# Rotated queries of the second attention: turned by the projection, halves swapped by on-chip DMA

**Trace summary.** The page is one execution under the profiler, slowest core; times in us unless marked ns, Lnnn a source line. Parts: engine busy times, 40 slices in busy tenths (PEclk is TensorE's granted clock), DMA queues, the critical chain, the costliest instruction groups (busy, mean ns, idle before and its releaser), DMA issues. The chain is left out here.

```text
span 1283.5 us, 22855 instructions
## 1 busy us (share of the span) xinstructions
PE 1166.3 (91%) x8092; PEld 1026.1 (80%) x8094; DVE 920.8 (72%) x2553; ACT 737.7 (57%) x1825; POOL 530.0 (41%) x725
## 2 busy tenths in 40 slices
PE   4798578999699999969999999999898999999998
PEld 2666357888578878869999999999897788888887
DVE  7899755844567877688898888888897544544544
ACT  2588353333288878656677776777676434334332
POOL 0565241222056455455467575466553222122221
PEclk9899779999789999979999999999999999999999
DMA  8000011221020000114113323112230323333221
GB/s 302 2 1 2 27 45 60 82 74 51 11 79 1 2 1 2 28 31 124 38 38 116 67 46 108 38 38 59 47 79 1 113 109 115 115 115 114 96 107 62
DMA packets 32064, 81.69 MB, mean 64 GB/s; under 512 B 5448, under 2 KB 9160, under 8 KB 30672
## 3 DMA queue, kind: packets, MB, share of 16 engines
q1 hardware_dynamic: 31952, 80.24, 20.3%
HBM read 60.13 MB, written 1.21 MB: 48 GB/s over the span
## 5 line engine op out<-in xcount | busy, mean ns | idle before, releaser
L1058 POOL TENSOR_TENSOR f_w_lo<-f_stage,f_w_hi 128x768 fp32r<-128x768 f32 x49 | 93.3, 1905 | 320.9 <-ACT f_w_hi L1084 320.9
L1714 POOL TENSOR_TENSOR ga_prob<-ga_prob,ga_rinv 128x128 f32<-128x128 f32 (+1 forms) x256 | 121.0, 509 | 112.4 <-DVE ga_rinv L1868 112.4
L1128 ACT ACTIVATE f_act_hi<-bank 128x512 fp32r<-128x512 f32 x98 | 58.7, 599 | 174.4 <-DVE bank L1233 174.4
L84 PE MATMUL bank<-f_h_hi,f_w_hi 128*128 128x512 f32 x392 | 155.1, 396 | 0.0
L85 PE MATMUL bank<-f_h_lo,f_w_hi 128*128 128x512 f32 x392 | 154.5, 394 | 0.0
L86 PE MATMUL bank<-f_h_hi,f_w_lo 128*128 128x512 f32 x392 | 153.9, 393 | 0.0
L1229 DVE TENSOR_TENSOR f_silu_weighted<-bank,f_wb 128x512 f32<-128x512 f32 x96 | 66.3, 690 | 114.9 <-ACT bank L1120 112.5
L1782 ACT ACTIVATE ga_prob<-ga_prob,ga_nmax 128x128 f32<-128x128 f32 (+1 forms) x256 | 113.4, 444 | 20.9 <-DVE ga_nmax L91 20.9
L1721 POOL TENSOR_TENSOR ga_swap<-ga_swap,ga_sin 128x512 f32<-128x512 f32 (+1 forms) x80 | 95.7, 1207 | 47.8 <-DMA ga_swap<-ga_raw 47.4
L84 PE MATMUL bank<-f_w_hi,f_act_hi 128*128 128x256 f32 x392 | 110.9, 283 | 4.8 <-DVE f_act_lo L1235 4.8
L1235 DVE TENSOR_TENSOR f_act_lo<-bank,f_act_hi 128x512 fp32r<-128x512 f32 x98 | 67.7, 691 | 65.1 <-ACT f_act_hi L1128 65.1
(11 more groups left out here) (342 smaller groups left out, 3868.5 us busy)
## 6 DMA issues: line engine op xcount, KB each, us to landing
f_wb<-f_w_rows SPq DMA_DIRECT2D x40, 512.0 KB, 4.2
f_stage<-in_f_weights SPq DMA_DIRECT2D x49, 384.0 KB, 3.0
ga_swap<-ga_raw SPq DMA_DIRECT2D x128, 128.0 KB, 2.3
ga_stage_wo<-in_ga_wo SPq DMA_DIRECT2D x4, 1024.0 KB, 7.5
ga_stage_w<-in_ga_w SPq DMA_DIRECT2D x2, 1408.0 KB, 6.2
ga_stage_w<-in_ga_w SPq DMA_DIRECT2D x2, 1152.0 KB, 5.7
la_wo<-in_la_wo SPq DMA_DIRECT2D x1, 2048.0 KB, 15.7
ga_swap<-ga_raw SPq DMA_DIRECT2D x32, 64.0 KB, 2.0
```

Source lines behind the costliest of these rows:

```text
L84: pe.matmul(out, ah, bh, start=start, stop=False, skip_group_check=True)
L1058: pool.tensor_tensor(w_lo[j][:], stage[j][:], w_hi[j][:].bitcast(F32), ALU.subtract).then_inc(s_lo, 1)
L1128: act.activation(act_hi[c][:], UP[c][:], ACT.Copy).then_inc(s_ahi, 1)
L1714: pool.tensor_tensor(prob[:, h, cols], prob[:, h, cols], rinv[:, h, t:t + 1].broadcast_to([P, cols.stop - cols.start]), ALU.mult).then_inc ...
```

**Starting point.**

| what | value |
|---|---|
| median of 3 runs | 1291.2 us (1288.52 to 1291.81) |
| the profiled execution: its own time, its span | 1285.3 us, 1283.5 us |
| busy, of the span: TensorE, VectorE | 1166.3 us, 920.8 us |
| busy, of the span: ScalarE, GpSimd | 737.7 us, 530.0 us |
| mean granted TensorE clock | 0.965 |

**Task.**

```python
...
def _L1_xattn_ref(q, kv, seg_id, W_kvc, W_dq, W_uq, W_qr, W_uk, W_kr, W_uv, W_o):
    H, HD, KVC, QC, R, LOOKBACK = 16, 128, 64, 96, 64, 8
    def _rope(x, L):   # cos, sin of position times frequency
        ...
        return jnp.concatenate([x1 * cos - x2 * sin, x1 * sin + x2 * cos], axis=-1)
    kv_c, q_c = kv @ W_kvc, q @ W_dq
    q_nope, q_rope = (q_c @ W_uq) ..., _rope((q_c @ W_qr) ..., lq)
    k_nope, v = (kv_c @ W_uk) ..., (kv_c @ W_uv) ...
    k_rope = _rope(kv_c @ W_kr, lk)
    scores = (q_nope . k_nope + q_rope . k_rope) / sqrt(HD + R)
    scores = where((k_ids <= seg_id) & (k_ids >= seg_id - LOOKBACK), scores, -1e30)
    return (softmax(scores) @ v) @ W_o
x = x + quantised_attention(layernorm(x));  x = x + experts_8(layernorm(x))
x = x + _L1_xattn_ref(layernorm(x), ...);   x = x + grouped_attention_and_experts_32(layernorm(x))
```

**Patch.** The projection now puts the 128 numbers of a query on the partitions and the 256 tokens of a batch in the columns, a pair of heads to a bank, so that the turns of the queries are left out. ScalarE copies it into one of two buffers, `raw`, two groups ahead. Two DMAs for each pair of heads move the rotated rows' halves crosswise into `swap`; VectorE multiplies the rows by cosines, GpSimd the swapped rows by sines (over all 128 partitions, of which 64 are zeros), VectorE adds both one group ahead, and the split reads the buffer in SBUF and no longer PSUM. The units of the softmax are taken by pair of heads first and by token half second. The loads for the grouped attention are issued by ScalarE's queue and no longer by SyncE's, and tables of cosines and sines in the new layout are loaded ahead. Two steps that begin the grouped attention move within the last group.

```diff
@@ -2155,55 +2163,64 @@
...
-        q = sb("q", [P, 2, HG, FW])
-        rot_a, rot_b = sb("rot_a", [P, 2, HG, RD]), sb("rot_b", [P, 2, HG, RD])
-        qT_hi, qT_lo = sb("qT_hi", [P, 2, HG, P], F32R), sb("qT_lo", [P, 2, HG, P], F32R)
+        raw, swap = sb("raw", [P, 2, 2, 2, S]), sb("swap", [P, 2, 2, S])
+        qT_hi, qT_lo = sb("qT_hi", [P, 2, 2, S], F32R), sb("qT_lo", [P, 2, 2, S], F32R)
...
+        pair = lambda p: bank[p][:].rearrange("p (h n) -> p h n", h=2)
+        table = lambda v: v[rope, :].unsqueeze(1).broadcast_to([RD, 2, S])
...
         @block.sync
         def _(sp):
-            ahead.sync_load(sp)
+            half = RD // 2
+            for n in range(B * NG):
+                for p in range(2):
+                    sp.wait_ge(s_raw, 2 * n + p + 1)
+                    wait_from_one(sp, s_roped, 2 * n + p - 1)
+                    first, second = slice(KVC, KVC + half), slice(KVC + half, KVC + RD)
+                    sp.dma_start(swap[first, p], raw[second, n % 2, p]).then_inc(s_sw[p], 16)
+                    sp.dma_start(swap[second, p], raw[first, n % 2, p]).then_inc(s_sw[p], 16)
             grouped.sync(sp)
 
         @block.gpsimd
         def _(pool):
-            def rope_sum(n, t):
+            def sines(n, p):
                 if n < B * NG:
-                    pool.wait_ge(s_rot, 6 * n + 3 * t + 3)
-                    pool.tensor_tensor(q[:, t, :, KVC:], rot_a[:, t], rot_b[:, t], ALU.add).then_inc(s_roped, 1)
+                    pool.wait_ge(s_sw[p], 32 * n + 32)
+                    pool.tensor_tensor(swap[:, p], swap[:, p], sinT[:].unsqueeze(1).broadcast_to([P, 2, S]),
+                                       ALU.mult).then_inc(s_sin, 1)
 
             def normalise(n, u):
                 pool.wait_ge(s_inv, 4 * n + u + 1)
                 pool.tensor_tensor(prob[:, u], prob[:, u], rinv[:, u, :].unsqueeze(2).broadcast_to([P, 2, S]),
                                    ALU.mult).then_inc(s_prob, 1)
 
-            for t in range(2):
-                rope_sum(0, t)
+            pool.wait_ge(s_tables, 32)
+            pool.wait_ge(s_zero, 1)
+            for p in range(2):
+                sines(0, p)
             for n in range(0, B * NG):
-                for u in range(2):
+                for p in range(2):
+                    sines(n + 1, p)
+                for u in range(4):
                     normalise(n, u)
-                rope_sum(n + 1, 0)
-                normalise(n, 2)
-                rope_sum(n + 1, 1)
-                normalise(n, 3)
...
@@ -2216,14 +2233,14 @@
             def q_copy(n, t):
                 if n < B * NG:
                     act.wait_ge(s_q, 2 * n + t + 1)
-                    act.activation(q[:, t], bank[t][:].rearrange("p (h f) -> p h f", h=HG), ACT.Copy).then_inc(s_qc, 1)
-                else:
+                    act.activation(raw[:, n % 2, t], pair(t), ACT.Copy).then_inc(s_raw, 1)
+                elif n > B * NG:
                     (grouped.values_high if t else grouped.swapped)(act, t)
 
-            def q_high(n):
-                for t in range(2):
-                    act.wait_ge(s_qT, 2 * n + t + 1)
-                    act.activation(qT_hi[:, t], heads(bank[t]), ACT.Copy).then_inc(s_qTh, 1)
+            def q_high(n, p):
+                if n < B * NG:
+                    act.wait_ge(s_roped, 2 * n + p + 1)
+                    act.activation(qT_hi[:, p], raw[:, n % 2, p], ACT.Copy).then_inc(s_qTh, 1)
@@ -2243,25 +2260,32 @@
...
             def softmaxed(n):
                 b = ahead.batch(n, NG + 3)
-                exps(n, (0, 1))
-                q_copy(n + 1, 0)
+                exps(n, (0,))
+                q_copy(n + 2, 0)
+                exps(n, (1,))
+                q_copy(n + 2, 1)
                 if b is not None:
                     ahead.scalar_hi(act, b, Y)
                 exps(n, (2,))
                 if n:
                     outputs_high(n - 1)
-                q_copy(n + 1, 1)
                 exps(n, (3,))
-                pT_copy(n, (0, 1))
+                q_high(n + 1, 0)
+                pT_copy(n, (0,))
+                q_high(n + 1, 1)
+                pT_copy(n, (1,))
 
             def begin(first):
                 q_copy(0, 0)
                 q_copy(0, 1)
-                q_high(0)
+                ahead.sync_load(act)
+                q_copy(1, 0)
+                q_copy(1, 1)
+                q_high(0, 0)
+                q_high(0, 1)
                 softmaxed(0)
 
             def step(cur, nxt, edge, renew):
-                q_high(nxt.n)
                 pT_copy(cur.n, (2, 3))
                 if nxt.n <= NCH:
@@ -2283,35 +2307,31 @@
...
-            def rotate(n, tiles=(0, 1)):
-                for t in tiles:
-                    if n == B * NG:
-                        (grouped.values_low if t else grouped.cosine)(dve, t)
-                        continue
-                    dve.wait_ge(s_qc, 2 * n + t + 1)
-                    cs = lambda v, lo, w: v[:, t, lo:lo + w].unsqueeze(1).broadcast_to([P, HG, w])
-                    q_bank = bank[t][:].rearrange("p (h f) -> p h f", h=HG)
-                    dve.tensor_tensor(rot_a[:, t], q_bank[:, :, KVC:], cs(key_cos, 0, RD), ALU.mult).then_inc(s_rot, 1)
-                    dve.tensor_tensor(rot_b[:, t, :, 0:half], q_bank[:, :, KVC + half:], cs(key_sin, 0, half),
-                                      ALU.mult).then_inc(s_rot, 1)
-                    dve.tensor_tensor(rot_b[:, t, :, half:], q_bank[:, :, KVC:KVC + half], cs(key_sin, half, half),
-                                      ALU.mult).then_inc(s_rot, 1)
-
-            def q_low(n):
-                for t in range(2):
-                    dve.wait_ge(s_qTh, 2 * n + t + 1)
-                    dve.tensor_tensor(qT_lo[:, t], heads(bank[t]), qT_hi[:, t].bitcast(F32),
-                                      ALU.subtract).then_inc(s_qTl, 1)
+            def cosine(n, p):
+                if n < B * NG:
+                    dve.wait_ge(s_sw[p], 32 * n + 32)
+                    dve.tensor_tensor(raw[rope, n % 2, p], raw[rope, n % 2, p], table(cosT), ALU.mult).then_inc(s_cos, 1)
+
+            def roped_sum(n, p):
+                if n < B * NG:
+                    dve.wait_ge(s_cos, 2 * n + p + 1)
+                    dve.wait_ge(s_sin, 2 * n + p + 1)
+                    dve.tensor_tensor(raw[rope, n % 2, p], raw[rope, n % 2, p], swap[rope, p], ALU.add).then_inc(s_roped, 1)
+
+            def q_low(n, p):
+                if n < B * NG:
+                    dve.wait_ge(s_qTh, 2 * n + p + 1)
+                    dve.tensor_tensor(qT_lo[:, p], raw[:, n % 2, p], qT_hi[:, p].bitcast(F32), ALU.subtract).then_inc(s_qTl, 1)
...
@@ -2326,32 +2346,46 @@
...
             def softmaxed(n):
-                maxima(n, n // NG)
-                rotate(n + 1, (0,))
+                for p in range(2):
+                    cosine(n + 1, p)
+                maxima(n, n // NG, (0, 1))
+                roped_sum(n + 1, 0)
+                if n == B * NG - 1:
+                    grouped.cosine(dve, 0)
+                maxima(n, n // NG, (2, 3))
+                roped_sum(n + 1, 1)
+                if n == B * NG - 1:
+                    grouped.values_low(dve, 1)
                 b = ahead.batch(n, NG + 3)
                 if b is not None:
                     ahead.vector_lo(dve, b, Y)
                 inverse(n, 2)
                 if n:
                     outputs_low(n - 1)
-                rotate(n + 1, (1,))
                 inverse(n, 3)
+                q_low(n + 1, 0)
+                if n:
+                    residual(n - 1, (n - 1) // NG)
...
-                if n:
-                    residual(n - 1, (n - 1) // NG)
 
             def begin(first):
-                rotate(0)
-                q_low(0)
+                dve.memset(swap[0:KVC], 0.0).then_inc(s_zero, 1)
+                dve.wait_ge(s_tables, 32)
+                for p in range(2):
+                    cosine(0, p)
+                for p in range(2):
+                    roped_sum(0, p)
+                for p in range(2):
+                    q_low(0, p)
                 softmaxed(0)
 
             def step(cur, nxt, edge, renew):
-                q_low(nxt.n)
                 softmaxed(nxt.n)
...
@@ -2367,33 +2401,25 @@
...
-            def project(g, tiles=(0, 1)):
-
-                for t in tiles:
-                    rows = tokens(2 * g.outer + t)
-                    last = split3(pe, bank[t][:], (qcT_hi[:, rows], qcT_lo[:, rows]),
-                                  (wa_hi[:].rearrange("p h f -> p (h f)")[:, bass.ts(g.inner, 512)],
-                                   wa_lo[:].rearrange("p h f -> p (h f)")[:, bass.ts(g.inner, 512)]), True, True)
-                    last.then_inc(s_q, 1)
-
-            def turn_q(n):
+            def project(g, p):
+                rows = slice(g.outer * S, (g.outer + 1) * S)
+                wait_from_one(pe, s_raw, 2 * g.n + p - 1)
+                for j in range(2):
```

(143 more changed lines are left out.)

**Outcome.** The kernel now needs 3.4% more time.

The changed kernel takes 1333.99 us (median; 1333.24 to 1336.75) against 1289.89 us for the kernel before in the same comparison: ratio 1.0345, 95% interval 1.0321 to 1.0368. It is slower by 44 us; 1286 us was predicted. The profiled execution took 1333.76 us, its span is 1332.0 us and its mean granted clock 0.948.

What follows compares the result with a forecast made beforehand. The prediction took TensorE to bound the second attention's groups; groups of about 10.1 us would gain 9 us over 15, less 4 us at the start: net 5 us, 1286 us, between 1276 and 1296.

Steps and rivals of the forecast that it cites:

- A group waits for the busiest engine: Second attention's sixteen groups: each group's time was taken from its busiest engine's work, giving groups of about 10.1 us.
- The groups are bound by TensorE, and lose 1.1 us of it: Second attention: TensorE busy 21.80 of 22 us; dropping transposes (0.88 us) and waiting (about 0.2) saves 16 us over 15 groups.
- VectorE will need 9.0 to 10.3 us a group: Second attention: VectorE rises from 8.3 us per group, as rotation takes 2.7 to 3.8 us in place of 2.0.
- ScalarE's floor is about 9 us: Second attention: ScalarE's work stays the same, so about 9 us per group remain as its floor.
- All 15 groups were counted alike: Second attention: the gain was taken as 0.6 us in each of 15 groups, 9 us in all.
- The start loses 4 us: First queries wait for a swap of 2.3 us or more, a product and a sum before their scores; estimated 4 us.
- At the strongest, VectorE becomes the bound at 11 us: 1299 us: Strongest opposite case: VectorE and GpSimd hold each other up, 0.25 us more per group; slower by over 0.3% had chance 0.22.

**Why the prediction was wrong.**

The prediction was 1286 us, a gain of 5 us; the kernel took 1334.0 us. The main cause is the work of the rotation on VectorE and GpSimd, which are also needed for the softmax of each group: with cosines, sums and sines on 32 of 256 columns, and everything else as in the change, the kernel took 1296.3 us, so that work is worth 37.7 of the 44 us, 33.8 of them in the groups (15 of them in 165.6 us in place of 199.3). With the sines alone shortened it took 1306.6 us, with the cosines and sums alone 1312.8.

- **A group waits for the busiest engine.** This step lay under the whole sum, and it failed. VectorE is busy 10.74 us in a plain group, one that splits no weights, and that would allow groups of 10.74; they took 12.26, because its work stands in a chain. In one group the scores began, VectorE was still at a split of queries of 1.50 us and two cosines of 2.27 us, took the first maximum after 3.2 us (1.0 before) and the first reciprocal after 6.1 us (3.1 before), and TensorE ran out of work and waited for the probabilities. Such waits came to 23.5 us between 401 and 560 us; the kernel before shows none. Nor is it the place of the cosines and sums alone: with the maxima ahead of them the kernel took 1337.2 us, as the delay moved to the later reciprocals (2.04 us) and to the low part of the output (1.72 us). With GpSimd's first normalisations put ahead of the sines as well it took 1376.2 us.
- **The groups are bound by TensorE, and lose 1.1 us of it.** The first half was right of the kernel before (10.64 us busy in a group of 10.74), but it did not carry over, and the second was too large: TensorE's work in a plain group fell by 0.64 us, to 10.00 us in a group of 12.21. Even with the rotation on an eighth of its columns TensorE has 9.97 us of work in a group of 11.06: the turned queries had filled time in which TensorE now waits, 0.40 us for the low part of the group's output and 0.69 us for the sum that adds the output to x. The predicted 16 us by TensorE alone was work taken off an engine whose next inputs did not come any sooner.
- **VectorE will need 9.0 to 10.3 us a group.** This term was too small: VectorE went from 7.68 to 10.74 us. (The terms given add up to 10.1 at most, not 10.3: 8.3, with 3.8 in place of 2.0.) Two products, two sums and two splits of the queries took 6.0 us in one group (2.27 for the cosines, 0.69 and 0.89 for the sums, 0.69 and 1.50 for the splits); before, rotation and splits took 3.3. At 0.69 us each the six would be 4.1 us; the other 1.9 us are, by estimate, time in which GpSimd's work held them. The split was left out of the sum: it kept its shape but reads two operands from SBUF now, and rose from 0.68 to 1.05 us. Sines on 32 columns, with no instruction of VectorE changed, brought its cosines from 874 to 686 ns and its work in a plain group to 9.47 us. A cosine of 64 columns took 222 ns at the median and up to 1204 beside whole sines, at most 223 beside short ones. The Trainium skill, page "SBUF — State Buffer", section "Who interferes with whom", says that a VectorE instruction with two SBUF inputs and a GpSimd instruction that reads SBUF exclude each other, the one that issues second blocking until the first is done. These cosines agree with it.
- **ScalarE's floor is about 9 us.** The work was right: 8.74 us in a plain group. It bound nothing by itself.
- **All 15 groups were counted alike.** The three that also split weights lost the most, 13.5 of the 32.8 us by which the groups grew (373.96 to 418.85 us against 362.25 to 393.64 before); the two longest took 16.2 and 15.7 us against 11.3 and 10.7 before. In one, the sines stand in GpSimd's queue behind the low part of a weight that waits 4.91 us for ScalarE, and VectorE's sum, with the later maxima and the reciprocals behind it, waits 2.94 us for the sines. The mean granted clock is 0.79 there, where TensorE was busy for 12.66 of 16.21 us.
- **The start loses 4 us.** It lost 9.9 us; the kind of delay was right. The first swap was waited for until 361.7 us beside the weight load, and until 355.5 us with the load put behind it; the kernel then took 1329.2 us.
- **At the strongest, VectorE becomes the bound at 11 us: 1299 us.** This named the right mechanism and very nearly the right busy time. It was priced as one engine's throughput, 0.25 us a group; along the chain it cost 1.5 us in a plain group and 2.2 us on average (32.8 us over 15).

What stays open is why groups with little rotation do not get below those of before. With the rotation on an eighth of its columns, and a copy of ScalarE's and the sum with x moved, TensorE still waited 0.40 and 0.44 us, a group took 10.94 us and the kernel 1300.3; with projections moved into TensorE's waits the kernel took 1325.5 us, and with the new waits of that order taken away 1307.4 us and 11.1 us a group, as TensorE then waited for probabilities. No order tried let the work that TensorE is spared reach the end of a group. The profiles also leave some 4 us beyond the start and the groups; one more rotation sum of the following stage was held there for about 5 us, which was not tested alone.

**What to carry to other kernels.**

Before moving work off the busiest engine, ask what its next input waits for: in a pipeline of engines with queues in order, freed time is a gain only if the chain around the loop gets shorter too, and work added to an engine of that chain lengthens it, here with the cosines ahead of the maxima (1334.0 us) as with them behind (1337.2 us). Price elementwise work by where its operands lie: two SBUF operands on VectorE beside GpSimd's products cost the holding as well as their own time (the split of the queries 1.05 us, and 0.68 with one operand in PSUM), so keep one operand in PSUM; keeping the two engines apart in time should do as well, which no run here shows. To separate work from order, shorten the operation and leave order and waits alone; here that settled in one run what two reorderings could not.

**What the runs showed of the hardware.**

A product of 64 columns on VectorE grew from 222 ns at the median to as much as 1204 ns beside GpSimd's sines. In the following stage a sum of 256 columns (415 ns at the least) lasted 5.18 us. The timelines of VectorE and of GpSimd in the kernel after, the latter from 729 to 734 us, show it:

```profile
728.91 5.18 DVE L1859 TENSOR_TENSOR ga_roped<-ga_roped,ga_swap 128x256 f32<-128x256 f32 x1 [0.50 <-POOL ga_swap L1721]
...
728.82 4.99 POOL L1721 TENSOR_TENSOR ga_swap<-ga_swap,ga_sin 128x512 f32<-128x512 f32 x4
```

GpSimd made four products of 512 columns back to back, from 728.82 us on for 4.99 us, and the sum that began at 728.91 ended only at 734.09, after the last of them. So a run of instructions without a gap can hold VectorE through all of it. It need not: in the kernel before, another such sum that began 0.76 us into five products without a gap (684.72 us, 6.33 us in all) took 1.50 us. The kernel before shows one long sum too (5.17 us). The Trainium skill, page "SBUF — State Buffer", section "Who interferes with whom", has the one that issues first take the shared ports for one whole instruction; the sum of 5.18 us, held through four, does not agree with that.

An on-chip swap that takes 2.0 us from issue to landing at the median was waited for 6.2 us longer when 2.5 MB of weights were loaded beside it (until 361.7 us, against 355.5 us with the load behind it).
